# Turning the split softmax maxima with VectorE's 32x32 blocks and four transfers instead of a TensorE transpose and a ScalarE copy

### What does this kernel compute?

```python
# block 1 (l1)
energy = jnp.einsum('bhqd,bhkd->bhqk', q, k)
att = jax.nn.softmax(energy, axis=-1) / D ** 0.5
out = jnp.einsum('bhqk,bhkd->bhqd', att, v)
...
# block 3 (l3): q and k are rotated first
scores = jnp.einsum('bhqd,bhkd->bhqk', q, k) / np.sqrt(HD).astype(np.float32)
scores = jnp.where(attn_mask[:, None, None, :], scores, -jnp.inf)
attn = jax.nn.softmax(scores, axis=-1)
out = jnp.einsum('bhqk,bhkd->bhqd', attn, v)
```

### What does the change do?

The split maxima are padded from 16 to 32 columns, with zeros written once. VectorE transposes them in blocks of 32x32 into `mturn`, after the reduce of the next head's tile with t = 1. Block b of 32 positions of every tile then lies in partitions 32b to 32b + 15, so four transfers, one for each b, put them in the rows of `QS_r`, in runs of 32 elements. TensorE's transpose, its place in the ring and ScalarE's copy are gone.

```diff
--- before.py
+++ after.py
@@ -59,9 +59,9 @@
 LDS = 4
 RING = 3
 LEAD = 14
-TURN = 3
+TURN = 1
 TILES = TT * B * H
-ITEMS = 2 * TILES + NH
+ITEMS = 2 * TILES
 
 
 SITES = ("l0_out", "l1", "l3_attn", "l3_mlp", "l2_attn", "l2_mlp")
@@ -132,11 +132,11 @@
         for n in ("qkp", "qk_used", "qk_low"):
             COUNTS[n] = (HEADED, NQK)
         COUNTS["qk_high"] = (("l3",), NQK)
-        for n in ("out_used", "max_split", "max_hi"):
+        for n in ("out_used", "max_split", "max_hi", "max_turned"):
             COUNTS[n] = (HEADED, NH)
         for i in range(LDS):
             COUNTS[f"pqk_{i}"] = (HEADED, 48 * (NQK // 4))
-            COUNTS[f"max_row_{i}"] = (HEADED, 16 * (NH // LDS))
+            COUNTS[f"max_row_{i}"] = (HEADED, 64 * (NH // LDS))
 
             COUNTS[f"stack_{i}"] = (HEADED, 16 * 4 * (NH // LDS))
         for i in range(2):
@@ -177,8 +177,8 @@
         mhalf = sb("mhalf", [P, NT])
         nmx = sb("nmx", [P, 4, TT])
         zeros8 = sb("zeros8", [P, 8])
-        msplit_r = sb("msplit", [P, 2, 16], F32R)
-        mrow = sb("mrow", [16, 4, P])
+        msplit, msplit_r = sb_r("msplit", [P, 2, 32])
+        mturn = sb("mturn", [P, 2, 32])
         Rs = sb("Rs", [P, B, P])
         nm2 = sb("nm2", [P, NT])
         sum2 = sb("sum2", [P, NT])
@@ -535,6 +535,7 @@
             last.then_inc(S["cond_cols"], 1)
 
         def dve_cond(dve):
+            nc.vector.memset(msplit_r[:, :, :].bitcast(F32), 0.0)
             nc.vector.memset(mhalf[:, :], -0.5)
             nc.vector.memset(zeros8[:, :], 0.0)
             nc.vector.memset(Vc[:, :, :, :], 1.0).then_inc(S["consts"], 1)
@@ -1007,14 +1008,7 @@
                     sp.dma_start(dst[:, part], pieces_r[:, i % 4, low, :].bitcast(F32)).then_inc(S[f"pqk_{i % 4}"], 16)
 
 
-
-        RING_AT = {("turn", 0): 0}
-        for s in range(TILES):
-            for half in range(2):
-                RING_AT[s, half] = len(RING_AT)
-            if s % TT == TURN and s // TT + 1 < NH:
-                RING_AT["turn", s // TT + 1] = len(RING_AT)
-        assert len(RING_AT) == ITEMS
+        RING_AT = {(s, half): 2 * s + half for s in range(TILES) for half in range(2)}
 
         def pe_heads(pe, L):
             def ring_bank(item):
@@ -1045,11 +1039,6 @@
                 nc.tensor.matmul(bank(b), KS_r[rows_, s, t * P:(t + 1) * P],
                                  QS_r[rows_, s, half * CW:(half + 1) * CW],
                                  start=True, stop=True).then_inc(S["ring_full"], 1)
-
-            def turn(e):
-                pe.wait_ge(*at("max_split", L, e + 1))
-                b = ring_bank(RING_AT["turn", e])
-                nc.tensor.transpose(PS[0:16, b, 0:P], msplit_r[:, e % 2, :].bitcast(F32), ident[:, :]).then_inc(S["ring_full"], 1)
 
             def values(u):
                 e, t = u // TT, u % TT
@@ -1070,10 +1059,8 @@
                 max_ready(g)
                 for half in range(2):
                     max_half(g, half)
-                if g == TT + 1:
-                    pe.wait_ge(*at("h", SITE[L], 2 * NC))
-                    turn(0)
             pe.wait_ge(*at("v", L, 2 * NC))
+            pe.wait_ge(*at("h", SITE[L], 2 * NC))
             for u in range(TILES):
                 e, t = u // TT, u % TT
                 g = u + LEAD
@@ -1081,7 +1068,7 @@
                     pe.wait_ge(*at("max_used", L, TILES))
                     pe_heads_out(pe, L, 0)
                 if t == 0:
-                    pe.wait_ge(*at(f"max_row_{e % LDS}", L, 16 * (e // LDS + 1)))
+                    pe.wait_ge(*at(f"max_row_{e % LDS}", L, 64 * (e // LDS + 1)))
                 if g < TILES:
                     max_ready(g)
                 for half in range(2):
@@ -1089,26 +1076,18 @@
                     if g < TILES:
                         max_half(g, half)
                     score_half(u, half, b)
-                if t == TURN and e + 1 < NH:
-                    turn(e + 1)
                 if u >= 2:
                     values(u - 2)
             values(TILES - 2)
             values(TILES - 1)
 
         def act_heads(act, L):
-            def turned(e):
-                item = RING_AT["turn", e]
-                act.wait_ge(*at("ring_full", L, item + 1))
-                nc.scalar.copy(mrow[:, e % 4, :], PS[0:16, item % RING, 0:P]).then_inc(S["ring_used"], 1)
-
             def out_copy(e):
                 act.wait_ge(*at("values", L, TT * (e + 1)))
                 if e >= 2:
                     act.wait_ge(*at(f"stored_{e % 2}", L, 16 * (e // 2)))
                 nc.scalar.copy(OE[:, e % 2, :], PS[:, 3, 0:256]).then_inc(S["out_used"], 1)
 
-            turned(0)
             for u in range(TILES):
                 e, t = u // TT, u % TT
                 for half in range(2):
@@ -1124,25 +1103,34 @@
                                          scale=HEADS[L]["scale"]).then_inc(S["ring_used"], 1)
                     if t == 1 and half == 1 and e:
                         out_copy(e - 1)
-                if t == TURN and e + 1 < NH:
-                    turned(e + 1)
             out_copy(NH - 1)
 
         def dve_heads(dve, L):
+            def turn(e):
+
+                dve.wait_ge(*at("max_split", L, e + 1))
+                if e >= 2:
+                    dve.wait_ge(*at(f"max_row_{(e - 2) % LDS}", L, 64 * ((e - 2) // LDS + 1)))
+                nc.vector.transpose(mturn[:, e % 2, :], msplit_r[:, e % 2, :].bitcast(F32)
+                                    ).then_inc(S["max_turned"], 1)
+
             for g in range(TILES):
                 dve.wait_ge(*at("max_scores", L, g + 1))
                 nc.vector.tensor_reduce(nmx[:, g // TT % 4, g % TT:g % TT + 1], bank2(4 + 2 * (g % 2)), AX.X, ALU.max,
                                         negate=True).then_inc(S["max_used"], 1)
+                if g % TT == TURN and g > TT:
+                    turn(g // TT - 1)
                 if g == TT * (H + 4) - 1:
                     dve_invert(dve, L, 0)
                 if g == TT * (H + 7) - 1:
                     dve_heads_out(dve, L, 0)
+            turn(NH - 1)
 
         def pool_heads(pool, L, loaded, weights):
             def split_max(e):
                 pool.wait_ge(*at("max_used", L, TT * (e + 1)))
                 if e >= 2:
-                    pool.wait_ge(*at("ring_full", L, RING_AT["turn", e - 2] + 1))
+                    pool.wait_ge(*at("max_turned", L, e - 1))
                 nc.gpsimd.tensor_tensor(msplit_r[:, e % 2, 0:8], nmx[:, e % 4, :], zeros8[:, :],
                                         ALU.add).then_inc(S["max_hi"], 1)
                 pool.wait_ge(*at("max_hi", L, e + 1))
@@ -1150,10 +1138,12 @@
                                         ALU.subtract).then_inc(S["max_split"], 1)
 
             def max_row(e):
-                pool.wait_ge(*at("ring_used", L, RING_AT["turn", e] + 1))
+                pool.wait_ge(*at("max_turned", L, e + 1))
                 top = GROUP + ROW_MAX
-                pool.dma_start(QS_r[top:top + 2, e % LDS, :].rearrange("p (t c) -> p t c", t=TT),
-                               mrow[:, e % 4, :]).then_inc(S[f"max_row_{e % LDS}"], 16)
+                dst = QS_r[top:top + 2, e % LDS, :].rearrange("p (t b i) -> p t b i", t=TT, i=32)
+                for b in range(4):
+                    pool.dma_start(dst[:, :, b, :], mturn[32 * b:32 * b + 16, e % 2, :]
+                                   ).then_inc(S[f"max_row_{e % LDS}"], 16)
 
             split_max(0)
             max_row(0)
```

### What does the profiler show before the change?

How to read it: one execution, slowest core, us unless ns; L and a number is a source line. 1 busy time by engine, 2 the same in 40 slices (tenths; PEclk the granted TensorE clock), 3 DMA queues, 4 the chain that set the end, 5 groups by cost and what they waited for, 6 DMA issues and landing times.

```text
span 1493.1 us, 24428 instructions
## 1 busy us (share of the span) xinstructions
PE 1349.2 (90%) x9496; PEld 814.6 (55%) x9496; DVE 1052.3 (70%) x1341; ACT 841.5 (56%) x1569; POOL 521.2 (35%) x719
## 2 busy tenths in 40 slices
PE   6988669999999997688996999889999999999798
PEld 5877433444433444565664888753444433445698
DVE  6658147999969997737554465878999979993532
ACT  3425316888868884233223561206888868887442
POOL 3545641332213335421124353552333323344120
PEclk9889868999979999889998999977999979999899
DMA  7010574545545531200000001464454545530101
GB/s 262 1 4 3 201 270 95 106 85 106 99 102 102 108 62 42 72 0 1 1 1 29 0 1 57 173 223 84 87 108 88 103 109 115 103 67 28 46 15 43
DMA packets 76453, 119.47 MB, mean 80 GB/s; under 512 B 16580, under 2 KB 46022, under 8 KB 75942
## 3 DMA queue, kind: packets, MB, share of 16 engines
q0 software_dynamic: 26848, 51.40, 17.6%
q1 hardware_dynamic: 48772, 65.68, 14.3%
q10 hardware_dynamic: 720, 0.83, 0.2%
HBM read 77.09 MB, written 36.04 MB: 76 GB/s over the span
## 4 chain that ended last, share of the span: by engine, by line
PE 75%; DVE 10%; DMA 6%; POOL 3%; issue 3%; SPq 2%; ACT 2%; ACTq 0%; POOLq 0%; DVEq 0%
PE PS L1036 22%; PE PS L1062 20%; PE PS L407 7%; PE PS L408 7%; PE PS L409 7%; PE PS L406 2%; PE PS L1352 2%; DMA pqk<-arena_r 2%; SPq L1007 2%; DVE xh L338 1%; DVE nmx L1134 1%; DMA arena_r<-mrow 1%; PE PS L533 1%; POOL hT_r L386 1%; PE PS L1045 1%
## 5 line engine op out<-in xcount | busy, mean ns | idle before, releaser
L1134 DVE TENSOR_REDUCE nmx<-PS 128x1 f32<-128x1024 f32 x512 | 624.9, 1224 | 73.8 <-PE PS L1036 56.2
L1123 ACT ACTIVATE arena<-PS 128x512 f32<-128x512 f32 x1024 | 555.7, 595 | 147.0 <-PE PS L1045 147.0
L1036 PE MATMUL PS<-arena_r 49*128 49x512 f32 x1024 | 399.6, 473 | 16.1 <-DMA arena_r<-mrow 6.2
L1045 PE MATMUL PS<-arena_r 51*128 51x512 f32 x1024 | 389.2, 461 | 0.0
L1062 PE MATMUL PS<-arena,Vc 128*32 128x256 f32 x4096 | 354.8, 420 | 2.3
L1036 PEld LDWEIGHTS PS<-arena_r 49*128 49x128 f32 x1024 | 166.6, 198 | 230.1 <-issue 198.7
L941 POOL DMA_DIRECT2D arena_r<-pqk x256 | 131.0, 518 | 233.6 <-PE PS L1045 224.7
L1062 PEld LDWEIGHTS PS<-arena,Vc 128*32 128x32 f32 x4096 | 115.3, 149 | 178.2 <-ACT arena L1123 137.2
L1045 PEld LDWEIGHTS PS<-arena_r 51*128 51x128 f32 x1024 | 161.4, 192 | 10.5 <-ACT arena L1123 9.1
L386 POOL TENSOR_TENSOR hT_r<-hT,hT_r 128x512 fp32r<-128x512 f32 x48 | 61.8, 1298 | 120.2 <-ACT hT_r L378 119.5
L378 ACT ACTIVATE hT<-PS,ab 128x512 f32<-128x512 f32 x56 | 43.3, 780 | 99.3 <-PE PS L361 99.3
(11 more groups left out here) (185 smaller groups left out, 2138.6 us busy)
## 6 DMA issues: line engine op xcount, KB each, us to landing
arena_r<-pqk POOLq DMA_DIRECT2D x256, 192.0 KB, 4.1
pqk<-arena_r SPq DMA_DIRECT2D x96, 256.0 KB
od<-OE SPq DMA_DIRECT2D x64, 128.0 KB
Vc<-arena SPq DMA_DIRECT2D x64, 64.0 KB, 3.5
aux<-od SPq DMA_DIRECT2D x16, 256.0 KB
aux<-rd SPq DMA_DIRECT2D x16, 256.0 KB
X<-in_x SPq DMA_DIRECT2D x4, 512.0 KB, 7.2
wA<-in_w_l SPq DMA_DIRECT2D x2, 1024.0 KB, 11.9
```

Source lines behind the costliest of these rows:

```text
L1036: last = nc.tensor.matmul(bank(4 + 2 * (g % 2) + half), QS_r[0:MAX_ROWS, s, t * P:(t + 1) * P], KS_r[0:MAX_ROWS, s, half * CW:(half + 1) * ...
L1045: nc.tensor.matmul(bank(b), KS_r[rows_, s, t * P:(t + 1) * P], QS_r[rows_, s, half * CW:(half + 1) * CW], start=True, stop=True).then_inc( ...
L1123: nc.scalar.activation(PT[:, u % 4, half * CW:(half + 1) * CW], bank(item % RING), ACT.Exp, scale=HEADS[L]["scale"]).then_inc(S["ring_used ...
L1134: nc.vector.tensor_reduce(nmx[:, g // TT % 4, g % TT:g % TT + 1], bank2(4 + 2 * (g % 2)), AX.X, ALU.max, negate=True).then_inc(S["max_used ...
```

### How fast was the old version?

| what | value |
|---|---|
| median of three runs | 1494.99 us |
| profiled execution, its own time | 1494.97 us |
| its span | 1493.1 us |
| mean granted TensorE clock | 0.923 |
| PE busy | 1349.2 us, 90% |
| DVE busy | 1052.3 us, 70% |
| ACT busy | 841.5 us, 56% |
| POOL busy | 521.2 us, 35% |

### Did it help?

Change in run time: +1.9%.

The changed kernel took 1527.2 us (median of 4 runs, 1505.92 to 1532.69) against 1491.88 us for the kernel before (median of 4, 1483.54 to 1519.97). The ratio is 1.0191, 95% interval 1.0113 to 1.0268: slower, by 17 to 40 us; whether by more than 2% is left open. The traced execution took 1532.69 us, the slowest of the four and 27 us above the fastest, so the costs read from its trace are those of a slow execution.

What follows compares the result with a forecast made beforehand. The prediction took TensorE to set the pace inside the heads: 1495.0 us less 12.4 for the transpose, plus 3 for the heads and 2 for the stages' first heads, gives 1487.6. It predicted 1488 us, range 1474 to 1510.

Steps and rivals of the forecast that it cites:

- TensorE sets the pace: Inside the heads TensorE bounds the time: 1.27 us for a plain tile, 1.47 us for the tile with the turn.
- each head is 0.20 us shorter: Removing TensorE's transpose and its ScalarE copy gives back 0.20 us in each of 62 heads, 12.4 us.
- VectorE hides one small transpose: VectorE's transpose per head, 0.2 us or less, is hidden by 0.25 us of idle time and two pairs of maxima banks.
- the fourth landing and the first score tile of a head meet: The fourth transfer lands at 513.8, the head's first score tile would start at 513.89; before, 2.5 us were to spare.
- the first heads of the two stages cost 2 us more: 2 us allowed for both stages' first heads, whose single transfer took up to 6.9 us: four of them land later still.
- 0.05 us a head, 3 us: Allowance, 0.05 us a head or 3 us, because the fourth landing and the first score tile meet within the sum's error.
- The slow end: Four transfers land 0.7 us later than summed, TensorE loses 0.5 us a head, about 1526 us; chance 0.08 for over 2% slower.

### Why the prediction failed

The forecast was 1488 us, no change to speak of; measured were 1527.2 us, and 1.9% (1.1 to 2.7%) slower.

The main cause is that the row of maxima of each head arrives with almost no time to spare. The three further issues put its last piece 1.7 us later, the first issue comes 0.4 us later than with TensorE's turn, and the shorter head takes 0.2 us; each landing is 0.25 us quicker. That left 0.5 us between a prompt landing and the tile that needs it, where the kernel before had 2.6 us. In the changed kernel 14 of 64 heads had a landing 2.5 to 6.9 us after the last issue, and 13 of these stopped TensorE; after the longer stops the clock fell to half. Sending the old TensorE-turned row in four transfers, and nothing else, cost 2.4% (1523.86 against 1486.47 us). The turn moved 1.26 us earlier with the four transfers kept took the loss away (1487.56 us); moved 1.26 us later it took 1610.94 us.

Step by step (a tile is 128 positions of a head; "account" is the traced execution of each kernel, tile by tile, against 1.265 us for a plain tile):

- That TensorE sets the pace, and that without the transpose each head is 0.20 us shorter, 12.4 us in all: held. Plain heads went from 10.44 to 10.21 us, about 14 us over the 62 heads.
- That VectorE hides one small transpose, put at 0.2 us or less: held. It took 0.20 us and no tile was longer. Four transposes of 0.84 us together, in a kernel that then sent one transfer, were not hidden and cost 0.24 us a head.
- That the fourth landing and the first score tile of a head meet within the error of the sum: nearly right; 0.1 us was forecast, 0.4 to 0.5 us is what a prompt landing leaves. The last of the four lands in 1.7 us, not 2.0, and an issue takes 0.57 us, not 0.61.
- That the first heads of the two stages cost 2 us more: the right way, and somewhat small. The first tile of the first stage began 2.9 us later than before, at 229.6 against 226.7 us; the time between the stages grew by 0.5 us.
- That 0.05 us a head, 3 us, covers the risk of late landings: this step failed. It took the median landing as if each head had it. The trace of before already gave 6.9 us as the longest landing, and with one head in five late the stops came to 15.8 us more than before, five times the allowance. What counts at a margin is the tail: before, 20 of 64 landings took over 2.4 us too, and nearly all fell into its 2.6 us.
- The clock was missing from the sum. A stop isn't paid once: after a landing that was 1.5 us too late, the eight value matmuls of a tile went from 0.60 to 1.02 us. Tiles at half clock cost 35.5 us more than before in the traced execution, over twice the stops. About 11 us of this followed a stop that isn't due to the transfers and stands in the kernel before as well, where the clock happened not to fall.
- The slow end, put at a chance of 0.08, was to come from 0.7 us of further delay in every head, 1526 us. The time came out there, but that is luck: 50 of 64 landings were prompt, and the rest paid for all.

The prompt landings took 2.0 us in the median for one transfer and 1.7 for each of four, and the rest up to 6.9 us. The Trainium skill, DMA: Bandwidth & Descriptors, section Anatomy of one DMA, puts the fixed cost of a transfer from GpSimd at about 2.0 us and constant. The trace agrees for the prompt ones and not for the rest; a sum by that page would have made the same mistake as mine.

On the clock the traces are plain that it falls after a stop, not what exactly decides it. In the changed kernel ten stops at full clock were 1.4 us or longer, and each was followed by the granted clock at half (1.2 GHz) within 4.3 us of its start, for 3 to 24 us; five stops of 0.7 to 1.1 us were not. The length doesn't decide it alone: in the kernel before a stop of 1.33 us was followed by a fall and two of 1.55 us were not, and with the maxima run one tile further ahead one of 1.78 us was not either. The Trainium skill, TensorE: Matmul & The Clock Gate, section The HAM clock gate, says that the clock follows how busy the array has been of late, which fits.

What stays open is why the 14 us don't show once the loss is gone. The kernel with the turn a tile earlier ties with the kernel before, at a lower clock: its median granted clock over ten runs was 0.922, that of the 19 runs of before 0.932. The runs compared at a clock of 0.921 to 0.924 averaged 1487.8 us (six) against 1493.7 us (four of before). So at equal clock it is 6 us ahead, and it gets less clock. Its trace says the same: 12 us less excess outside stops and half clock than before, and 8 us more at half clock. Whether its shorter spare time (1.9 against 2.6 us) or something else lowers the clock was not separated: the attempt to give it more spare time, by running the maxima a tile further ahead, came with slower landings (2.4 instead of 2.0 us in the median) and took 1496.37 us against 1477.15 us.

### What carries over to other kernels?

A transfer that a pacing engine waits for needs as much spare time as its slow landings take, not its median; look at the maximum, count how many landings exceed the time that is left, and see what other transfers stand beside the longest ones. Splitting one transfer in four adds three issues (0.57 us each here) to the path of the last piece, so issue earlier by as much, or do the work ahead of it in a form that one transfer can carry. When TensorE loses time, look at the granted clock too: the spell after a stop can cost more than the stop. One trace has few such spells, so set the clock of all runs beside it.

### What did the runs show of the hardware?

- Four back-to-back transfers from GpSimd of 16 pieces of 128 bytes (2 KB in all for each) cost 0.57 us each to issue and each landed in 1.7 us in the median; the single transfer with pieces of 512 bytes cost 0.61 us and landed in 2.0 us.
- The longest landings stand beside bulk transfers. In the kernel before, the changed one and the four variants with the same lead, the five longest of 64 landings (3.6 to 8.6 us) were those of the very first head and of four heads whose transfers were issued within 10 us of a group of four loads of 256 KB by SyncE. No run moved these loads.
- Late landings go with fetches of instructions, by the packets of the trace: between a head's first issue and its last landing a packet of an instruction queue (16 KB, most about 1 to 1.4 us, or 8 KB) began in 12 of the 14 late heads of the changed kernel and in 17 of the 50 prompt ones; in the kernel before in 18 of 20 and 8 of 44. This is an association, and a late head has more time to catch such a packet. In a stretch that is as long for all heads of a kernel (up to 1.6 us after the last issue) it was 10 of 14 against 17 of 50, and before 15 of 20 against 8 of 44; no run tested it.
- One VectorE transpose of 128x32 in fp32 took 0.20 us, and one of 32x32 also 0.20 us, so the four blocks in one instruction cost a fourth. The kernel takes the four blocks of the one instruction from four groups of partitions, which is why four transfers follow it. The Trainium skill, VectorE: DVE Perf Modes, section The three transpose paths, says that VectorE turns 32x32 blocks only.
